# Helical attention by four heads at a time, and table fills issued behind the first weights

## The chip, the cores and the metric

One core of a Trainium2 chip runs the whole program in one launch. The metric is the device time in microseconds, the median of the runs. TensorE (PE) multiplies, and its weight loads (PEld) are instructions of their own; VectorE (DVE), ScalarE (ACT) and GpSimd (POOL) work on tiles in on-chip memory; SyncE (SP) issues most DMAs. Each engine takes its instructions in program order and waits on semaphores.

## The reference

Two layers work on 16 sequences of 256 tokens of 128 channels. Every step is a layer normalisation, a block, and a residual add. The blocks are: lookahead attention (16 heads of 64), a top-2 mixture of 8 experts, latent attention, the mixture again; then helical attention (16 heads of 8), a routed mixture, delta attention, and the routed mixture again. The helical block is, in short:

```
q, k, v = x @ Wq.T + bq, x @ Wk.T + bk, x @ Wv.T + bv            # 16 heads of 8
q_hel, k_hel = einsum(qh, Whel) + bhel, einsum(kh, Whel) + bhel  # 64 features: 32 pairs
qn, kn = l2norm of each pair, then scrambled along the sequence
attn = softmax(0.5 * (qh . kh) / sqrt(8) + 0.5 * (qn . kn) / 32)
out = (attn @ vh) @ Wo.T + bo
```

## The kernel before, in words

The program runs its blocks as phases, one after the other, with a barrier of all engines between them. Inside a phase each engine has a program of its own, and the order on each engine is written out by hand; loops are skewed, so that one pass (a turn) does different steps of several neighbouring turns.

**Start.** `load_and_constants` loads x and lets GpSimd build constants and `empty`, a tile with which slot tables in DRAM are filled for the mixtures later. The first layer normalisation follows. In `lookahead_attention` SP issues the four fills (L306, L308), then for each of 8 pairs of heads the weights `w` (L313) and `wo` (L315). TensorE's first projection (L363) needs `w` and `xs`, a copy that GpSimd makes.

**Mixtures.** `top2_mixture` (phases fa, fb: 71 tiles of 128 token slots) and `routed_mixture` (fc, fd: 39 tiles) loop over tiles that belong to one expert each. For a tile TensorE transposes the input (`turn_x`), multiplies it with the expert's first weights at an address read into a register (`up`, or `both`), transposes the hidden tile (`turn_h`) and multiplies it with the second weights (`lower`). Each of these has two waits: one on the input, one on the buffer that it writes.

**Helical attention.** The setup (phase ls) computes q and k by channel (`qk`), v by token (`v`), `stack` (for every half of the heads and every sequence, the scrambled pairs by side, on partitions by head and coordinate), and `helT`, the helical weights by pair of heads, zero outside the pair's rows. The loop (phase lm) has 64 turns; a turn does two sequences (`i`) for a pair of heads (`h`), four score matrices of 256 x 256. For each of the two units:

- `helical` (PE, L1758): four products of all 128 rows by 128 columns; `components` (DVE, L1887) adds the bias.
- `squares` (POOL, L1732, L1735), `clamp` (DVE, L1896), `inverse_root` (ACT, L1829, L1834): one over the norm.
- `units` (DVE, L1904): components times that, one multiplication for each head's 64 rows. The other 64 rows of `unit` hold 8 rows of q and k, put there by `features` (SP, L1715: a DMA for each head), and zeros, so that one product gives both parts of a score.
- `score` (PE, L1769): per head two products of 128 rows, 256 columns; `maximum` (DVE, L1914); `exps` (ACT, L1845) with the row sums read out of the accumulator.
- `turn` (PE, L1779): four transposes; `keep_turned` (ACT, L1853) copies them.
- `attend` (PE, L1790): per head four products with transposed probabilities as 128-column weights and 8 columns of v; `weigh` and `collect` (DVE, L1921, L1927) divide by the sum and write `heads`, by token.

A float32 product is two instructions (passes) on TensorE, a transpose one. The output stage (phase lo, `token_projection`) transposes `heads` chunk by chunk (L1980), copies (L1994), multiplies by Wo (L1985) and adds to the residual (L2008).

## Time and profile before

| what | value |
|---|---|
| median of 3 runs (lowest to highest) | 4413.18 us (4410.03 to 4414.11) |
| the profiled execution, its span | 4403.01 us, 4401.3 us |
| busy: PE, PEld | 3398.4 us (77%), 2798.6 us (64%) |
| busy: DVE, ACT, POOL | 2698.6 (61%), 1907.2 (43%), 1609.0 (37%) |
| mean granted TensorE clock | 0.881 |

Busy shares are means over phases with different limits, so the profile is read by phase. [...] Times in the rows are microseconds from the start of the span, unless marked ns. A row of the table by stage gives the stretch, its length, the busy time of PE, PEld, DVE, ACT and POOL with their instructions, the granted clock, the share of the DMA engines, and GB/s. In a timeline a row gives the start, the length from the first start to the last end, and the count of a run of equal instructions, with the idle time of the engine before it and what ended that. A group has its count, busy time, mean ns of one, and idle time before. A line of one operation has ns min/median/max and first to last start. `128*64` at a product are the rows and columns of its weights.

### The profile page before, as it was taken

To read this page: it belongs to the slowest core of one execution; us is meant where nothing else is said; L and a number is where in the kernel's file an instruction comes from. 1 tells how busy PE (TensorE), PEld (TensorE's weight loads), DVE (VectorE), ACT (ScalarE), POOL (GpSimd) and SP (SyncE) were. 2 spreads that over 40 slices of the span, in tenths; PEclk is the share of its full clock that TensorE was granted. 3 is DMA by queue.
4 is the path that set the end of the run, shared out by engine and by line. 5 is a ranking of instruction groups with operands and counts; after the bars stand their busy time and mean duration, and the time that the engine had idled before them with its cause. 6 is when DMAs were issued, how large, how long until landed. Compare 5 with 4: busy or idle time off the path is not lost. (4 is left out here: it accounts for less than half of the span.)

```text
span 4401.3 us, 91493 instructions
## 1 busy us (share of the span) xinstructions
PE 3398.4 (77%) x23484; PEld 2798.6 (64%) x23484; DVE 2698.6 (61%) x8449; ACT 1907.2 (43%) x5752; POOL 1609.0 (37%) x2825
## 2 busy tenths in 40 slices
PE   0999999999994649999983838999999685433176
PEld 0888888888883536777763616888888563322155
DVE  2566666666663365666661444777777255999954
ACT  0555555555551215555541324666666233211122
POOL 1222222222223734444435622333333051666633
PEclk6999999999995869999995969999999697766578
DMA  9000000000001220000002210000000121000003
GB/s 154 3 4 4 0 4 4 4 1 4 4 0 53 86 58 8 2 4 3 2 3 65 84 49 5 6 6 6 6 6 6 33 59 29 1 1 1 1 18 88
DMA packets 137483, 96.03 MB, mean 22 GB/s; under 512 B 21552, under 2 KB 127296, under 8 KB 137088
## 3 DMA queue, kind: packets, MB, share of 16 engines
q1 hardware_dynamic: 124160, 67.30, 6.9%
q0 software_dynamic: 13184, 27.19, 1.8%
q8 instruction: 49, 0.80, 0.1%
q14 instruction: 90, 0.74, 0.1%
HBM read 45.86 MB, written 43.87 MB: 20 GB/s over the span
## 5 line engine op out<-in xcount | busy, mean ns | idle before, releaser
L340 POOL TENSOR_TENSOR aa_prob<-aa_prob,aa_inv 128x128 f32<-128x128 f32 (+1 forms) x512 | 249.2, 508 | 991.5 <-DVE aa_inv L556 991.5
L363 PE MATMUL aa_proj<-aa_xs,aa_w 128*128 128x256 f32 x1280 | 362.3, 398 | 86.4 <-DMA aa_w<-in_L_attn_a_W_qkv 85.0
L471 ACT ACTIVATE aa_qkv<-aa_proj 128x512 f32<-128x512 f32 x384 | 229.4, 597 | 331.4 <-PE aa_proj L363 270.7
L650 POOL TENSOR_TENSOR ab_prob<-ab_prob,ab_inv 128x128 f32<-128x128 f32 (+1 forms) x512 | 248.8, 507 | 334.2 <-DVE ab_inv L805 327.5
L773 ACT ACTIVATE ab_prob<-ab_ps_score,ab_low 128x128 f32<-128x128 f32 (+1 forms) x512 | 211.7, 424 | 303.5 <-PE ab_ps_turn L707 301.5
L1845 ACT ACTIVATE lm_prob<-lm_ps_score,lm_low 128x256 f32<-128x256 f32 x512 | 237.7, 470 | 234.8 <-DVE lm_low L1914 160.5
L1790 PEld LDWEIGHTS lm_ps_out<-la_v,lm_probT 128*128 128x128 f32 x2048 | 253.3, 191 | 72.4 <-issue 66.1
L1732 POOL TENSOR_TENSOR lm_sq<-lm_comp 128x512 f32<-128x512 f32 x128 | 133.7, 1044 | 441.2 <-DVE lm_comp L1887 441.2
L363 PEld LDWEIGHTS aa_proj<-aa_xs,aa_w 128*128 128x128 f32 x1280 | 213.8, 191 | 118.8 <-issue 86.5
L529 DVE SCALAR_TENSOR_TENSOR aa_look<-aa_th_look,aa_ahead 128x384 f32<-128x384 f32 x256 | 183.2, 716 | 161.9 <-ACT aa_th_look L477 161.9
L2174 PE MATMUL dr_bank<-da_rT,da_spread 128*128 (+1 forms) x256 | 95.8, 462 | 240.6 <-ACT dr_RW L2192 232.9
L1769 PE MATMUL lm_ps_score<-lm_unit 128*128 128x256 f32 x1024 | 270.5, 387 | 5.5 <-DVE lm_unit L1904 5.5
L1790 PE MATMUL lm_ps_out<-la_v,lm_probT 128*128 (+1 forms) x2048 | 257.2, 252 | 19.0 <-issue 13.3
L2224 POOL TENSOR_TENSOR dr_toward<-dr_S,XN 128x64 f32<-128x64 f32 x512 | 180.8, 372 | 212.8 <-DVE dr_S L2253 150.5
L260 PE MATMUL n_turned<-ident,XN 128*128 128x128 f32 x256 | 55.6, 370 | 234.3 <-DVE XN L242 234.1
L799 DVE TENSOR_REDUCE ab_low<-ab_ps_score 128x1 f32<-128x128 f32 (+1 forms) x512 | 147.1, 349 | 141.3 <-PE ab_ps_score L700 141.3
L1914 DVE TENSOR_REDUCE lm_low<-lm_ps_score 128x2 f32<-128x512 f32 x256 | 176.4, 689 | 92.9 <-PE lm_ps_score L1769 90.9
L482 ACT ACTIVATE aa_th_su<-aa_look_su 128x384 f32<-128x384 f32 x256 | 125.7, 491 | 242.8 <-PE aa_look_su L407 242.8
L488 ACT ACTIVATE aa_prob<-aa_minus,aa_low 128x128 f32<-128x128 f32 (+1 forms) x512 | 225.4, 444 | 0.9 <-DVE aa_low L548 0.9
L2174 PEld LDWEIGHTS dr_bank<-da_rT,da_spread 128*128 128x128 f32 x256 | 58.7, 236 | 255.6 <-issue 245.9
L536 DVE SCALAR_TENSOR_TENSOR aa_gated<-aa_th_su,aa_look_su 128x384 f32<-128x384 f32 x256 | 141.8, 554 | 108.3 <-ACT aa_th_su L482 106.7
L1904 DVE TENSOR_TENSOR lm_unit<-lm_comp,lm_inv_n 64x512 f32<-64x512 f32 x256 | 201.4, 787 | 1.9 <-ACT lm_inv_n L1834 0.2
(507 smaller groups left out, 9960.3 us busy)
## 6 DMA issues: line engine op xcount, KB each, us to landing
rt_pairs<-rt_empty SPq DMA_DIRECT2D x2, 4615.0 KB, 36.4
rt_slots<-rt_empty SPq DMA_DIRECT2D x2, 2515.5 KB, 39.7
fa_xin<-rt_back SPq DMA_DIRECT2D x8, 512.0 KB, 7.3
fb_xin<-rt_back SPq DMA_DIRECT2D x8, 512.0 KB, 7.3
lm_unit<-la_qk SPq DMA_DIRECT2D x256, 16.0 KB
XN<-rt_back SPq DMA_DIRECT2D x8, 512.0 KB, 5.7
fa_xin<-rt_pairs SPq DMA_DIRECT2D x1, 3315.0 KB
fb_xin<-rt_pairs SPq DMA_DIRECT2D x1, 3315.0 KB
```

Of the source, the lines that this page charges most:

```text
L340: ins = nc.gpsimd.tensor_tensor(prob[:, h, a:b], prob[:, h, a:b], inv[:, h, t:t + 1].broadcast_to([P, b - a]), ALU.mult)
L363: ins = nc.tensor.matmul(proj[:, i * SEQ:(i + 1) * SEQ], w[:, m, :], xs[:, k, :], start=True, stop=True)
L471: nc.scalar.activation(qkv[:, k, j, :, :].rearrange("p a b -> p (a b)"), proj[:], ACT.Copy, scale=SCALE if j == 0 else 1.0).then_inc(kept, 1)
L488: nc.scalar.activation(prob[:, h, a:b], minus[:, h, a:b], ACT.Exp, bias=low[:, h, t:t + 1], scale=-1.0, accum_out=total[:, h, t:t + 1]).th ...
L529: nc.vector.scalar_tensor_tensor(out=look[:, h, :], in0=th_look[:, h, :], scalar=1.0, in1=ahead[:], op0=ALU.add, op1=ALU.mult).then_inc(lo ...
L650: ins = nc.gpsimd.tensor_tensor(prob[:, h, a:b], prob[:, h, a:b], inv[:, h, t:t + 1].broadcast_to([P, b - a]), ALU.mult)
L773: nc.scalar.activation(prob[:, h, a:b], ps_score[:, h, a:b], ACT.Exp, bias=low[:, h, t:t + 1], accum_out=total[:, h, t:t + 1]).then_inc(ex ...
L1769: ins = nc.tensor.matmul(ps_score[:, h, c * SEQ:(c + 1) * SEQ], unit[:, j, i, h, 0, c, :], unit[:, j, i, h, 1, :, :], start=True, stop=True)
L1790: ins = nc.tensor.matmul(ps_out[:, i, (2 * h + s) * HD:(2 * h + s + 1) * HD], probT[:, h, t, s * P:(s + 1) * P], v[:, bass.ds((n % BATCH) ...
L1845: nc.scalar.activation(prob[:, h, s, :], ps_score[:, h, s * SEQ:(s + 1) * SEQ], ACT.Exp, bias=low[:, h, s:s + 1], accum_out=totals[:, i, h ...
L1904: ins = nc.vector.tensor_tensor(unit[rows, j, i, h], comp[rows, j, i], inv_n[rows, j, i].unsqueeze(2).broadcast_to([64, 2, 2, HALF]), ALU. ...
L2224: nc.gpsimd.tensor_tensor(toward[:, :, part], S[:, :, part], WV[:, half, :, part, j], ALU.add).then_inc(toward_ok, 1)
```

## The change

- In `lookahead_attention` SP issues the fills after `w` and `wo` of the first pair of heads.
- In the mixtures' tile loops `turn_x` waits for arrival only at the first tile of each part, and the waits of `turn_x`, `up` (`both`) and `turn_h` on the buffer that they write go.
- Helical attention takes four heads of one sequence in a turn (`u`); there are 64 turns as before, and the lag of the skewed loop is 5 for 3. `helT` has two halves for eight pairs. SP stages one sequence of `stack` (`stage`, every second turn, one buffer), and `helical` takes four products of 32 rows by 256 columns. `unit` holds two heads of 64 rows without zeros; the 8 rows of q and k go into `feat`, 32 rows for each head. `score` adds 8 products of 64 rows and 8 of 32 rows into four banks. `attend` uses v as weights: 8 values and 24 ones (`vq`, GpSimd), so that the output lies by channel, with the row sums beneath; its outputs stand in four groups of 32 partitions. ScalarE copies them (`keep_out`), SP scatters outputs and sums by 8 DMAs a turn (`outputs`). `exps` no longer sums. Of the four copies of transposes VectorE takes one.
- The output stage takes one over the sums as exp(-ln) on ScalarE, multiplies on VectorE, and multiplies by Wo without transposes.

```diff
# lookahead_attention, SP's queue
-     for slots in rt.slots2:
-         sp.dma_start(slots.rearrange("(j p) c -> p j c", p=P), empty[:]).then_inc(emptied, 16)
-     for slots in rt.slots:
-         sp.dma_start(slots.rearrange("(j p) c -> p j c", p=P), empty[:, 0:rt.tiles, 0:rt.ROW]
-                      ).then_inc(emptied, 16)
      for p in turns(sp, PAIRS):
          reached(sp, projected, 3 * BATCH * p)
          sp.dma_start(w[:], w_dram[:, :, bass.ds(p * P, P)]).then_inc(w_in, 16)
          reached(sp, y_mm, BATCH * p)
          sp.dma_start(wo[:], W_out[bass.ds(p * P, P), :]).then_inc(wo_in, 16)
+         if isinstance(p, int):
+             for slots in rt.slots2:
+                 sp.dma_start(slots.rearrange("(j p) c -> p j c", p=P), empty[:]).then_inc(emptied, 16)
+             for slots in rt.slots:
+                 sp.dma_start(slots.rearrange("(j p) c -> p j c", p=P), empty[:, 0:rt.tiles, 0:rt.ROW]
+                              ).then_inc(emptied, 16)
      sp.wait_ge(emptied, 64)
# top2_mixture, TensorE (routed_mixture: the same four waits)
  def turn_x(j):
-     pe.wait_ge(arrived[part_of(j)], 16)
-     reached(pe, x_ok, j - 1)
+     if j == PARTS[part_of(j)][0]:
+         pe.wait_ge(arrived[part_of(j)], 16)
      nc.tensor.transpose(ps_t[:, j % 2, 0:P], xin[:, j, 2:P + 2], sh.ident[:]).then_inc(x_mm, 1)
  def up(j):
      owners[j] = nc.tensor.value_load(owner[0:1, j:j + 1], min_val=0, max_val=E - 1)
      pe.wait_ge(x_ok, j + 1)
-     reached(pe, bias_ok, j - 1)
      nc.tensor.matmul(ps_up[:, j % 2, 0:F], xT[:, j % 2, :],
                       w1[:, bass.ds(owners[j], 1), :].rearrange("p a c -> p (a c)"),
                       start=True, stop=True).then_inc(up_mm, 1)
  def turn_h(j):
      pe.wait_ge(bias_ok, j + 1)
-     reached(pe, h_ok, j - 1)
      for i in range(2):
...
# helical_attention, setup
+ UNITS = 4
-     helT = ph.sb("helT", [P, PAIRS, 2, P])
+     helT = ph.sb("helT", [P, 2, 2, P])
-     heads = sh.XN
+     heads, totals = sh.XN[:].rearrange("p t c -> p (t c)"), sh.XNT
-                 for g in range(1, 5):
-                     turn(g)
+                 turn(1)
...
# helical_attention, the loop (lm): its new lines
+ def features(half, b, r):
+     m = 2 * BATCH * half + 2 * b + r
+     reached(sp, score_mm, UNITS * (m - 1))
+     for u in range(UNITS):
+         head = 8 * half + 4 * r + u
+         sp.dma_start(feat[32 * u:32 * u + HD, r, :, :], qk[head * HD:(head + 1) * HD, :, bass.ds(b * SEQ, SEQ)]
+                      ).then_inc(feat_ok[r], 16)
+ def outputs(half, b, r):
+     o = 2 * BATCH * half + 2 * b + r
+     sp.wait_ge(out_ok, o + 1)
+     for u in range(UNITS):
+         head = 8 * half + 4 * r + u
+         for buf, row in ((heads, 32 * u), (totals, 32 * u + HD)):
+             sp.dma_start(buf[head * HD:(head + 1) * HD, bass.ds(b * SEQ, SEQ)],
+                          outT[row:row + HD, r, :]).then_inc(moved[r], 16)
+ def stage(n):
+     reached(sp, hel_mm, 2 * n)
+     sp.dma_start(staged[:], stack[:, :, bass.ds(n, 1), :].rearrange("p a z s -> p a (z s)")
+                  ).then_inc(staged_ok, 16)
+ def step(half, b, last=False):
+     for r in range(2):
+         if not isinstance(b, int) or b >= 2:
+             outputs(half, b - 2, r)
+         elif half > 0:
+             outputs(half - 1, b + BATCH - 2, r)
+         features(half, b, r)
+         if r == 0 and not last:
+             stage(half * BATCH + b + 1)
...
# GpSimd
+ def body(m, j):
+     q, w = m - 1, m - 4
+     reached(pool, out_mm, m - 5)
+     if live(q, TURNS):
+         squares(q, 1 - j, 0)
+         squares(q, 1 - j, 1)
+     if live(w, TURNS):
+         values(w, j)
...
# TensorE
+ def attend(o, j):
+     pe.wait_ge(vq_ok, o + 1)
+     pe.wait_ge(kept, 3 * o + 3)
+     pe.wait_ge(kept_too, o + 1)
+     pe.wait_ge(comp_ok, min(2 * o + 9, 2 * TURNS) if isinstance(o, int) else 2 * o + 9)
+     for t in range(2):
+         for u in range(UNITS):
+             ins = nc.tensor.matmul(ps_out[32 * u:32 * u + 32, :], vq[:, j, t, u, :], probT[:, u, t, :],
+                                    start=t == 0, stop=t == 1)
+     ins.then_inc(out_mm, 1)
+ def score(m, j):
+     for i in range(2):
+         pe.wait_ge(unit_ok, 2 * m + i + 1)
+         reached(pe, exp_ok, 8 * (m - 1) + 4 * i + 4)
+         for c in range(2):
+             for h in range(2):
+                 rows = slice(64 * h, 64 * h + 64)
+                 nc.tensor.matmul(ps_score[:, 2 * i + h, c * SEQ:(c + 1) * SEQ], unit[rows, j, i, c, 0:P],
+                                  unit[rows, j, i, :, P:SEQ], start=c == 0, stop=False)
+     pe.wait_ge(feat_ok[j], 16 * UNITS * (m // 2 + 1))
      for c in range(2):
+         for u in range(UNITS):
+             rows = slice(32 * u, 32 * u + 32)
+             ins = nc.tensor.matmul(ps_score[:, u, c * SEQ:(c + 1) * SEQ],
+                                    feat[rows, j, 0, c * P:(c + 1) * P], feat[rows, j, 1, :],
+                                    start=False, stop=c == 1)
+             if c == 1:
+                 ins.then_inc(score_mm, 1)
+ def turn(o, u):
+     pe.wait_ge(exp_ok, 8 * o + 2 * u + 2)
+     if u == 0:
+         reached(pe, kept, 3 * o - 1)
+     elif u == 1:
+         reached(pe, kept, 3 * o)
+     elif u == 2:
+         pe.wait_ge(kept, 3 * o + 1)
+     else:
+         pe.wait_ge(kept_too, o + 1)
+     for t in range(2):
+         for c in range(2):
+             ins = nc.tensor.transpose(ps_turn[:, u % 2, t * SEQ + c * P:t * SEQ + (c + 1) * P],
+                                       prob[:, u, c, t * P:(t + 1) * P], sh.ident[:])
+     ins.then_inc(turned, 1)
+ def helical(m, j):
+     pe.wait_ge(wh_ok, m // (2 * BATCH) + 1)
+     pe.wait_ge(staged_ok, 16 * (m // 2 + 1))
+     reached(pe, comp_ok, 2 * m)
+     reached(pe, out_ok, m - 4)
+     for c in range(2):
+         for i in range(2):
+             rows = slice(32 * (2 * j + i), 32 * (2 * j + i) + 32)
+             ins = nc.tensor.matmul(ps_hel[:, i, c * SEQ:(c + 1) * SEQ], wh[rows, c, :],
+                                    staged[rows, :, :],
+                                    start=True, stop=True)
      ins.then_inc(hel_mm, 1)
  def body(m, j):
+     a, o, w = m - 3, m - 4, m - 5
+     if live(w, TURNS):
+         attend(w, 1 - j)
+     if live(a, TURNS):
+         score(a, 1 - j)
+     if live(o, TURNS):
+         turn(o, 0)
+         turn(o, 1)
+     if live(m, TURNS):
+         helical(m, j)
+     if live(o, TURNS):
+         turn(o, 2)
+         turn(o, 3)
+ skewed(pe, TURNS, LAG, body)
...
# ScalarE
+ def exps(a, u):
+     act.wait_ge(low_ok, UNITS * a + u + 1)
+     reached(act, turned, UNITS * (a - 1) + u + 1)
+     for c in range(2):
+         nc.scalar.activation(prob[:, u, c, :], ps_score[:, u, c * SEQ:(c + 1) * SEQ], ACT.Exp,
+                              bias=low[:, u, c:c + 1]).then_inc(exp_ok, 1)
+ def keep_turned(o, u):
+     act.wait_ge(turned, UNITS * o + u + 1)
+     reached(act, out_mm, o)
+     nc.scalar.activation(probT[:, u].rearrange("p t s -> p (t s)"), ps_turn[:, u % 2, :],
+                          ACT.Copy).then_inc(kept, 1)
+ def keep_out(w, j):
+     act.wait_ge(out_mm, w + 1)
+     reached(act, moved[j], 16 * 2 * UNITS * (w // 2))
+     nc.scalar.activation(outT[:, j, :], ps_out, ACT.Copy).then_inc(out_ok, 1)
  def body(m, j):
+     r, a, o, w = m - 1, m - 3, m - 4, m - 5
      if live(r, TURNS):
          inverse_root(r, 1 - j)
+     if live(w, TURNS):
+         keep_out(w, 1 - j)
+     if live(o, TURNS):
+         keep_turned(o, 0)
+     if live(a, TURNS):
+         for u in range(UNITS):
+             exps(a, u)
+     if live(o, TURNS):
+         keep_turned(o, 2)
+         keep_turned(o, 3)
+ skewed(act, TURNS, LAG, body)
...
# VectorE
+ def keep_turned(o):
+     dve.wait_ge(turned, UNITS * o + 2)
+     reached(dve, out_mm, o)
+     nc.vector.tensor_copy(probT[:, 1].rearrange("p t s -> p (t s)"), ps_turn[:, 1, :]).then_inc(kept_too, 1)
...
+ def units(r, j, i):
+     dve.wait_ge(inv_ok, r + 1)
+     reached(dve, score_mm, UNITS * (r - 1))
+     nc.vector.tensor_tensor(unit[:, j, i], comp[:, j, i],
+                             inv_n[:, j, i].unsqueeze(1).broadcast_to([P, 2, SEQ]), ALU.mult
+                             ).then_inc(unit_ok, 1)
...
  def body(m, j):
+     r, a, o = m - 1, m - 3, m - 4
+     if live(r, TURNS):
+         clamp(r, 1 - j)
+     if live(a, TURNS):
+         maximum(a, 0)
+         maximum(a, 1)
+     if live(o, TURNS):
+         keep_turned(o)
+     if live(a, TURNS):
+         maximum(a, 2)
+         maximum(a, 3)
+     if live(m, TURNS):
+         components(m, j, 0)
+         components(m, j, 1)
      if live(r, TURNS):
          units(r, 1 - j, 0)
          units(r, 1 - j, 1)
+ skewed(dve, TURNS, LAG, body)
...
# output stage (lo), in place of token_projection
+ @block.scalar
+ def _(act):
+     for c in range(CH):
+         cols = slice(c * 512, (c + 1) * 512)
+         reached(act, inv_ok, c - 1)
+         nc.scalar.activation(logs[:, c % 2, :], totals[:, cols], ACT.Ln).then_inc(log_ok, 1)
+         act.wait_ge(log_ok, c + 1)
+         nc.scalar.activation(totals[:, cols], logs[:, c % 2, :], ACT.Exp, scale=-1.0).then_inc(inv_ok, 1)
+ @block.vector
+ def _(dve):
+     for c in range(CH + 1):
+         if c < CH:
+             cols = slice(c * 512, (c + 1) * 512)
+             dve.wait_ge(inv_ok, c + 1)
+             nc.vector.tensor_tensor(heads[:, cols], heads[:, cols], totals[:, cols], ALU.mult
+                                     ).then_inc(normed, 1)
+         if c > 0:
+             dve.wait_ge(y_mm, c)
+             dve.wait_ge(shifted, c)
+             x = sh.X[:, 4 * c - 4:4 * c, :]
+             nc.vector.tensor_tensor(x, x, bank[:, (c - 1) % 2, :].rearrange("p (t c) -> p t c", t=4), ALU.add
+                                     ).then_inc(added, 1)
+ @block.tensor
+ def _(pe):
+     for c in range(CH):
+         pe.wait_ge(normed, c + 1)
+         reached(pe, added, c - 1)
+         for i in range(4):
+             ins = nc.tensor.matmul(bank[:, c % 2, i * P:(i + 1) * P],
+                                    heads[:, (4 * c + i) * P:(4 * c + i + 1) * P], woT[:], start=True, stop=True)
```

## Rows read from the trace of the kernel before

**Rows 1.** The table by stage: the start, and the helical loop.

```profile
0.00:112.00 112.00, 6.84 (x32) 4.65 (x32) 25.62 (x75) 6.30 (x10) 15.12 (x32) 0.67 0.90 153
...
2697.00:3423.00 726.00, 706.53 (x5068) 627.17 (x5068) 516.82 (x952) 457.34 (x1403) 252.40 (x257) 1.00 0.03 6
```

**Rows 2.** The timeline of the start.

```profile
35.08 18.18 SPq L306 DMA_DIRECT2D rt_pairs<-rt_empty  x2
...
91.08 13.89 SPq L313 DMA_DIRECT2D aa_w<-in_L_attn_a_W_qkv  x1
...
112.44 2.05 PE L363 MATMUL aa_proj<-aa_xs,aa_w 128*128 128x256 f32 x4 [78.69 <-DMA aa_w<-in_L_attn_a_W_qkv]
```

**Rows 3.** The DMA issues: count, KB each, median us to landing.

```profile
fa_w<-in_L_ffn_W SPq DMA_DIRECT2D x1, 1024.0 KB, 5.4
...
ab_w<-in_L_attn_b_w_kv_up SPq DMA_DIRECT2D x8, 128.0 KB, 2.5
...
ls_hel<-in_L_attn_a_Whel SPq DMA_DIRECT2D x32, 2.0 KB, 1.9
```

**Rows 4.** Groups of the helical loop, 2750 to 3400 us.

```profile
L1769 PE MATMUL lm_ps_score<-lm_unit 128*128 128x256 f32 x913 | 239.6, 385 | 0.0
L1790 PE MATMUL lm_ps_out<-la_v,lm_probT 128*128 x1824 | 229.0, 252 | 17.5 <-issue 12.5
...
L1845 ACT ACTIVATE lm_prob<-lm_ps_score,lm_low 128x256 f32<-128x256 f32 x456 | 211.7, 470 | 211.9 <-DVE lm_low L1914 141.3 <-DVE lm_inv L1921 70.6
...
L1914 DVE TENSOR_REDUCE lm_low<-lm_ps_score 128x2 f32<-128x512 f32 x228 | 157.1, 689 | 79.4 <-PE lm_ps_score L1769 77.6
...
L1732 POOL TENSOR_TENSOR lm_sq<-lm_comp 128x512 f32<-128x512 f32 x114 | 118.6, 1041 | 403.4 <-DVE lm_comp L1887 403.4
...
L1735 POOL TENSOR_TENSOR lm_n<-lm_sq 128x256 f32<-128x256 f32 x114 | 106.1, 930 | 16.3
```

**Rows 5.** The timeline of one turn in the helical loop.

```profile
3107.99 1.03 PE L1769 MATMUL lm_ps_score<-lm_unit 128*128 128x256 f32 x4
...
3110.30 0.96 PE L1790 MATMUL lm_ps_out<-la_v,lm_probT 128*128 x8
```

**Rows 6.** The timeline of TensorE in the first attention.

```profile
1001.29 0.60 PE L389 MATMUL aa_ps_score<-aa_qkv 64*128 64x256 f32 x4
1001.72 0.60 PE L393 MATMUL aa_term_turn<-aa_qkv 64*128 64x256 f32 x4
...
1008.85 0.65 PE L423 MATMUL aa_ps_out<-aa_probT,aa_qkv 128*64 128x256 f32 x4
1009.33 0.39 PE L426 MATMUL aa_ps_out<-aa_probT,aa_qkv 128*64 128x128 f32 x4
```

**Rows 7.** SP's queue: the feature DMAs' line, and a load of the setup.

```profile
L1715 SPq DMA_DIRECT2D lm_unit<-la_qk x256: 707/710/847, 2689.3 to 3403.2; - x128
L1715 SPq FUSED_REGOPS  x192: 46/58/136, 2699.5 to 3403.1; - x192
...
2617.53 0.58 SPq L1589 DMA_DIRECT2D la_bias<-in_L_attn_a_bhel  x1
```

**Rows 8.** Groups of the helical setup, 2615 to 2690 us.

```profile
L1668 ACT ACTIVATE la_helT<-ls_bank 128x512 f32<-128x512 f32 x4 | 2.2, 594 | 1.0 <-PE ls_bank L1614 1.0
```

**Rows 9.** The timeline of the output stage behind the loop.

```profile
3428.25 0.60 ACT L1994 ACTIVATE lo_srcT<-lo_bank 128x512 f32<-128x512 f32 x1 [3.44 <-PE lo_bank L1980]
...
3431.01 0.69 DVE L2008 TENSOR_TENSOR X<-X,lo_ps_y 128x512 f32<-128x512 f32 x1 [4.75 <-PE lo_ps_y L1985]
...
3434.63 0.69 DVE L2008 TENSOR_TENSOR X<-X,lo_ps_y 128x512 f32<-128x512 f32 x1 [2.93 <-PE lo_ps_y L1985]
```

**Rows 10.** The timeline of one tile in the first top-2 mixture.

```profile
1515.90 0.30 PEld L1000 LDWEIGHTS fa_ps_up<-fa_w,fa_xT 128*128 128x128 f32 x2 [0.25 <-issue]
```

**Rows 11.** Stretches of the delta stage: PE busy, granted clock, DMA, GB/s.

```profile
3760.00:3764.00 4.00, 3.48 (x17) 1.00 0.01 2
...
3768.00:3772.00 4.00, 0.00 (x0) 0.50 0.00 0
```

More of the change, by code:

```diff
@@ L49, in skewed, with skewed_part @@
         body(n, n % unroll)
+def skewed_part(eng, lo, hi, body):
+    head = 6 if lo == 0 else 0
+    for n in range(lo, lo + head):
+        body(n, n % 2)
+    with eng.Fori((lo + head) // 2, hi // 2) as m:
+        for k in range(2):
+            body(2 * m + k, k)
 def live(n, steps):
@@ L1603, in _ @@
                                                     channel_multiplier=1).then_inc(picked, 1)
-                blocks = [raw[:, i, :] for i in range(4)] + [hel[:, p, c, :] for p in range(PAIRS) for c in range(2)]
+                blocks = [raw[:, i, :] for i in range(4)] + [hel[:, half, c, :] for half in range(2) for c in range(2)]
                 @block.tensor
@@ new lines, in _ @@
+                    sp.wait_ge(bare, 1)
+                    stage(0)
+                    for half in range(2):
+                        step(half, 0)
+                        step(half, 1)
+                        with sp.Fori(2, BATCH - 1) as b:
+                            step(half, b)
+                        step(half, BATCH - 1, half == 1)
+                    for b in range(BATCH - 2, BATCH):
+                        for r in range(2):
+                            outputs(1, b, r)
+                    for r in range(2):
+                        sp.wait_ge(moved[r], 16 * 2 * UNITS * (TURNS // 2))
@@ L1734, in squares @@
                         pool.wait_ge(sq_ok, n + 1)
[L1735 to L1746 removed]
+                        nc.gpsimd.tensor_tensor(n2[:, j, i], sq[:, i, 0, :], sq[:, i, 1, :], ALU.add).then_inc(n2_ok, 1)
```

297 lines of the change are left out of this document (78 added, 219 removed).

## The prediction

> **What bounds the kernel now.** I read the table by stage first, since the chain of waits that the page gives only follows the last few per cent of the span. In it the helical loop keeps TensorE busy 706.5 of 726 us at granted clock 1.00, while VectorE, ScalarE and GpSimd are far from full [rows 1]: there the instruction stream of TensorE is the time. The first 112 us of the span are the opposite: TensorE is busy 6.8 us, the DMA engines 0.90 [rows 1]. The timeline of the start says why: the four fills of the slot tables go out from 35.1 on, the first attention weights behind them at 91.1, and the first projection matmul, at 112.4, has waited 78.7 us for them [rows 2].
>
> **The fills behind the first weights.** Nothing in front of the weights is left on SP's queue at 35.1. Their 384 KB lie between a 128 KB load (2.5 us to landing) and one of 1024 KB (5.4 us) [rows 3]: 2.5 + 2.9 x 256/896 = 3.3 us, with the semaphore the first matmul stands at about 39. The term is 112.4 - 39 = -73 us. The fills now run under the first attention pair, whose engines read on-chip tensors only; the next weights are asked for after a whole pair, long after about 120, when the fills end. Bounds: -74, and -60 if the weights' own issue still takes the 13.9 us that it took in the crowded queue [rows 2].
>
> **The helical loop, what TensorE has to do.** 228 maxima, four in a turn, make 57 turns in a window of 650 us: 11.40 us a turn [rows 4]. Its TensorE work: 16 score passes (each product is two instructions), 32 passes of the attend (weights of 128 columns for 8 moving columns), 16 transposes and 16 helical passes: the score's 912 and the attend's 1824 over 57 in [rows 4]; the other two have 912 as well. Four score passes span 1.03 with the last lasting 0.38, so one takes 0.217; eight attend passes span 0.96 with the last 0.25, so one takes 0.10 to 0.11 [rows 5], and the other two kinds I count alike. That is 3.5 + 3.5 + 1.8 + 1.8 = 10.6 of 11.4 us.
> After the change the scores are 8 products of 64 rows in pairs and 8 of 32 rows in fours; the attend is 8 products of 256 columns in fours (32-column groups), the helical products 4 of 32 rows in pairs. For pairs the trace has rows: four 64-row passes of 256 columns start 0.43 before the next line's, and the four 64-column passes 0.48 [rows 6], which is what one product alone takes with full rows (2 x 0.217). So pairs cost one. For fours no row stands here; the bounds are one (full overlap) and two (they run as pairs). I take one, since pairs lose nothing: S = 4 x 0.43 + 2 x 0.43, with 0.1 for a change of grouping twice and 0.17 to the last result = 2.9; A (attend) = 2 x 0.43 + 0.1 = 1.0; helical 0.9; transposes 1.8. The sum is 6.6, so TensorE no longer is the bound and the order of waits must be followed.
> [...]
>
> **What is late next.** Three loops close over the turn.
> Loop 1, TensorE to ScalarE and back: the attend stands ahead of the next score on TensorE, and waits for ScalarE's last two copies of transposes, which stand behind all eight exponentials. From the end of S: VectorE does two maxima, its new copy, two maxima, 5 x 0.69 [rows 4] and 0.14 to start = 3.6; ScalarE's last pair of exponentials follows 0.17 later, 0.47 each [rows 4] or overlapping (the accumulator reads between them go), then two copies of 0.6 [rows 8]: 5.5 to 5.9; A and S: 9.4 to 9.8 us. A tail of 0.1 to 0.2 for semaphores is in it. VectorE itself loses the split multiplications (4 to 2) and gains a copy: 6.6 us busy, hidden.
> Loop 2, SP's queue: a turn issued 4 DMAs; now it issues 4 of features, 8 that scatter outputs and sums, and half a stage of the stack. A feature DMA of 8 rows takes 0.71 and its register work 0.06 [rows 7], with a gap 0.8. An output DMA is 8 rows of one run, not shown; its bounds are the small 32-row load (0.58) [rows 7] and the feature DMA. 8 x (0.64 to 0.81) + 4 x 0.8 + 0.3 + 0.3 for waits = 8.9 to 10.3.
> Loop 3, over two turns: the one staging buffer. Its DMA stands behind 8 outputs and 4 features, and those wait for the copy of the attend; the helical product waits for it; the path goes on through the bias add, GpSimd's two squares and two sums, the clamp, the two roots on ScalarE and, behind them, the next copy of the attend. 12 DMAs 8.4 to 9.8, stage 0.5, landing about 2 (1.9 for the small loads of 2 KB [rows 3]; none on chip has a row), helical 1.1, bias 0.7, GpSimd 2 x (1.04 + 0.93 + 0.15) = 4.2 [rows 4], clamp 0.5, roots 1.4, copy 0.5: 19.3 to 20.7, or 9.7 to 10.4 a turn.
> The three lie together and touch: the exponentials of the third and fourth head need the prob buffers that the last two transposes read, and these stand behind the helical product, so when loop 3 makes that late, loop 1 is longer too. So T lies towards the upper ends: I take 10.1, with 9.4 to 10.8 as bounds.
> The loop as a whole: now from the first feature DMA at 2689.3 [rows 7] to the first copy of the output stage at 3428.3 [rows 9], 739 us. After: the lag grows from 3 to 5 turns. Before the first score come two memsets and a stage (4.5 us) and three helical products, two of which wait for the squares and roots of the turn before (about 8 each): 20. Behind the last score come loop 1's 5.5, A, the copy, 8 output DMAs and a landing: 16, the last S 2.9 and 0.6 to the next stage. So 63 T + 39.5 = 676, a term of -63 (-107 at 9.4, -19 at 10.8).
>
> **The rest.** Setup: of four groups of head blocks one is left; three copies with their transposes, each copy 0.6 [rows 8], -2 (0 to -3). Output stage: a chunk went through transposes, a copy, and products in 3.62 us (from one add to the next, 3431.01 to 3434.63) [rows 9], 8 of them. Now ScalarE does a logarithm and an exponential (1.3), VectorE a product and an add (2 x 0.69 = 1.4), TensorE the same products; 8 x 1.4 plus a fill and drain of 5 is 17 of 29: -12 (-7 if GpSimd's adds slow VectorE, to -15).
> Expert loops: of some eight waits a tile on TensorE four go. They waited for nothing that is late; but each tile has a gap of 0.25 before its first weight load that no semaphore explains ("issue") [rows 10]. If the queue's own instructions make it, waits removed shrink it: for 2 x 71 tiles I take 0.08, for 2 x 39 tiles 0.05, -15 in all; ends 0 (the register load makes the gap) and -40 (the whole gap goes).
>
> **Sum.** -73 - 63 - 2 - 12 - 15 = -165 on the profiled execution of 4403.0 (span 4401.3), 4238. That execution lies 10.2 below the median of 4413.2, so the forecast is 4248. All low ends give -239, 4174; all high ends -86, 4327.
>
> **Rivals.**
> (a) Slower: TensorE's clock. Each turn TensorE now stands idle some 2.6 us between the last transpose and the attend, once the maxima and exponentials set the pace. [...] 7%.
> (b) Fours run as pairs: S and A take 0.87 more each, loop 1's 9.8 becomes T = 11.5, the loop 764, +25; total 4336. For it: no row of four. Against: the pairs lose nothing. 12%.
> (c) SP's queue dearer than its rows: outputs written to rows at changing addresses at 1 us each make 8 + 3.8 = 12 a turn; the loop 795, total 4367. Against: all 256 feature DMAs, at fixed and at changing addresses, last 0.71 to 0.85 [rows 7]. 6%.
> (d) The fills do not free the start, because another load still holds the weights: 4248 + 73 = 4321. The timeline shows none. 4%.
>
> **How the numbers follow.** The forecast has 71%. About 9 us (0.2%) either way is what a measurement of this kernel can tell from no change. Cases (b) to (d) are still faster; slower is (a), 7%; the same is where clock and queue trouble meet, 2%; faster 91%. The range takes in the ends of the sum, (d) and (b): 4180 to 4345; (a) and (c) stay out.
>
> **What would show it.** The first projection matmul near 39 us; the helical loop's maxima every 2.5 us on average, its length near 676; on TensorE 32-row passes in fours starting 0.43 to 0.45 a four; the granted clock above 0.95 there; SP issuing almost without a break; adds in the output stage 1.4 apart; the gap of 0.25 shorter. Wrong it is if a turn takes over 10.8 us, with the cause read from what the attend, the score and the helical product wait for: copies (loop 1), features or stage (SP), or long passes (clock, fours).

## The result, and the profile after

The changed kernel takes 4302.7 us (median; 4299.9 to 4306.6), the kernel before 4412.0 (4410.0 to 4414.1): ratio 0.9753, 95% interval 0.9736 to 0.9770. That is 109 us less, inside the range of 4180 to 4345, but a third short of the forecast of 4248.

The span of the profiled execution falls from 4401.3 to 4303.4 us, by 97.9 (the profiled execution of before lies 9 us below its median, so the medians differ by more). From landmarks in both traces, first start to first start:

| stage | forecast | measured, us |
|---|---|---|
| start: first projection matmul, 112.4 to 39.7 | -73 | -72.7 |
| expert loops: 105.3, 106.2, 69.7, 70.6 to 94.3, 95.4, 68.2, 68.3 | -15 | -25.6 |
| helical setup, from its first copy of q to the loop: 66.0 to 61.2 | -2 | -4.8 |
| helical loop: 739.0 to 747.9 | -63 | +8.9 |
| output stage, to the next mixture's first product: 72.1 to 60.9 | -12 | -11.2 |
| delta stage, first to last step: 430.9 to 442.2 | 0 | +11.3 |
| all else | 0 | -3.8 |

One term carries the miss, the loop (72 us); a stage whose code the change does not touch adds 11. That the total stands in the range is no merit of the loop's term, which was to lie between -107 and -19: the range is wide, and the fills carry most of the gain.

The start, in the timeline after (start, length, operation), which answers to [rows 2]: the weights go out first, and the matmul follows 4.6 us later while the fills are still being issued.

```profile
35.09 0.61 SPq L318 DMA_DIRECT2D aa_w<-in_L_attn_a_W_qkv  x1
...
36.43 24.58 SPq L323 DMA_DIRECT2D rt_pairs<-rt_empty  x2
...
39.71 2.05 PE L374 MATMUL aa_proj<-aa_xs,aa_w 128*128 128x256 f32 x4 [5.96 <-DMA aa_w<-in_L_attn_a_W_qkv]
```

The helical loop, where [rows 1] showed TensorE full at clock 1.00. First the loop as a whole, then stretches of one turn (columns as in the table by stage: length, busy PE, PEld, DVE, ACT, POOL, granted clock as a share of full speed, DMA, GB/s):

```profile
2700.00:3250.00 550.00, 420.63 (x3526) 282.09 (x3527) 342.73 (x490) 298.89 (x685) 215.16 (x246) 0.86 0.08 18
...
2903.74:2905.31 1.57, 1.56 (x17) 0.53 (x17) 1.25 (x2) 0.00 (x0) 1.57 (x2) 0.62 0.08 14
2905.31:2908.31 3.00, 3.00 (x20) 2.25 (x16) 0.43 (x1) 0.87 (x2) 1.48 (x3) 0.63 0.10 17
2908.31:2909.39 1.08, 1.08 (x19) 0.73 (x17) 0.00 (x0) 0.67 (x2) 0.00 (x0) 1.00 0.43 121
2909.39:2912.60 3.21, 3.18 (x28) 2.39 (x24) 3.01 (x6) 2.47 (x7) 0.00 (x0) 1.00 0.03 8
2912.60:2914.87 2.27, 0.00 (x1) 0.01 (x1) 2.27 (x4) 2.13 (x6) 1.29 (x2) 0.89 0.05 11
2914.87:2916.73 1.86, 1.86 (x17) 0.59 (x17) 1.28 (x2) 0.00 (x0) 1.86 (x2) 0.50 0.04 9
```

The reader is to see a clock that changes inside a turn: full from the 32-row scores (2908.31) to the last transpose, then 2.3 us in which TensorE has nothing to do, then a mean of 0.50 to 0.63 for the attend and the 64-row scores. Of the 21 stretches of 1 us from 2900 to 2921, each shows 1.00 or 0.50 but three in which the clock changes (0.56, 0.74, 0.68). So a mean of 0.50 to 0.63 says that 0.50 stands there for about three quarters of the time or more, and that is where the loop is serial. The timeline of that turn, TensorE, VectorE and ScalarE together:

```profile
2903.74 1.63 PE L1813 MATMUL lm_ps_hel<-lm_probT,lm_vq 128*32 128x256 f32 x16 [2.34 <-ACT lm_probT L1904]
2905.31 3.08 PE L1824 MATMUL lm_ps_score<-lm_unit 64*128 64x256 f32 x16
2908.31 1.15 PE L1830 MATMUL lm_ps_score<-lm_feat 32*128 32x256 f32 x16
2909.39 1.09 PE L1848 MATMUL lm_ps_turn<-ident,lm_prob 128*128 128x128 f32 x8
2909.59 1.29 DVE L1934 TENSOR_REDUCE lm_low<-lm_ps_score 128x2 f32<-128x512 f32 x2 [2.37 <-PE lm_ps_score L1830]
2910.57 3.18 ACT L1898 ACTIVATE lm_prob<-lm_ps_score,lm_low 128x256 f32<-128x256 f32 x8
2913.63 1.10 ACT L1904 ACTIVATE lm_probT<-lm_ps_turn 128x512 f32<-128x512 f32 x2
2914.87 1.93 PE L1813 MATMUL lm_ps_hel<-lm_probT,lm_vq 128*32 128x256 f32 x16 [2.30 <-ACT lm_probT L1904]
2916.73 3.79 PE L1824 MATMUL lm_ps_score<-lm_unit 64*128 64x256 f32 x16
...
2921.86 1.09 PE L1848 MATMUL lm_ps_turn<-ident,lm_prob 128*128 128x128 f32 x8
```

This is loop 1 of the prediction, link by link: attend, scores, maxima, exponentials, the two copies, attend. From the first maximum to the next attend are 5.28 us (forecast 5.5 to 5.9). From the attend to the first transpose are 5.65, and 6.99 in the turn after it, where 3.9 had been counted. A turn is 11.25 us on average: (747.9 - 39)/63, with the 39 us of fill and drain as forecast. What waits, in 600 us of the loop (us in all, times, longest):

```profile
PE lm_ps_hel L1813 <- ACT lm_probT L1904: 122.8, 53, 2.3
...
PE lm_ps_hel L1860 <- DMA lm_staged<-la_stack: 17.5, 10, 1.8
...
SPq L1733 <- ACT lm_outT L1910: 45.0, 44, 3.1
```

### The profile page after: what moved, and what is told of

Same layout as the page of the kernel before. It is cut to its first block and busy times, and to the rows that moved or that the text cites. A ratio compares the mean times of both kernels' runs of the same rounds, so it can differ in the third digit from the quotient of the medians.

```text
span 4303.4 us, 87712 instructions
## 1 busy us (share of the span) xinstructions
PE 3207.1 (75%) x22928; PEld 2524.5 (59%) x22928; DVE 2627.0 (61%) x8135; ACT 1840.7 (43%) x5245; POOL 1635.4 (38%) x2885
## 5 line engine op out<-in xcount | busy, mean ns | idle before, releaser
L1778 POOL TENSOR_TENSOR lm_sq<-lm_comp 128x512 f32<-128x512 f32 x128 | 161.2, 1259 | 398.7 <-DVE lm_comp L1945 392.4
L1934 DVE TENSOR_REDUCE lm_low<-lm_ps_score 128x2 f32<-128x512 f32 x256 | 164.2, 683 | 152.8 <-PE lm_ps_score L1830 152.8
L1898 ACT ACTIVATE lm_prob<-lm_ps_score,lm_low 128x256 f32<-128x256 f32 x512 | 200.1, 480 | 17.8 <-PE lm_ps_turn L1848 14.3
L1813 PE MATMUL lm_ps_hel<-lm_probT,lm_vq 128*32 128x256 f32 x1024 | 96.2, 508 | 148.1 <-ACT lm_probT L1904 139.5
L1824 PE MATMUL lm_ps_score<-lm_unit 64*128 64x256 f32 x1024 | 191.1, 534 | 5.0 <-ACT lm_prob L1898 5.0
L270 PEld LDWEIGHTS n_turned<-ident,XN 128*128 128x128 f32 x256 | 37.5, 184 | 252.2 <-DVE XN L252 252.2
L1824 PEld LDWEIGHTS lm_ps_score<-lm_unit 64*128 64x128 f32 x1024 | 135.6, 271 | 70.6 <-issue 47.1
```

What stands on the lines that cost most here:

```text
L1778: nc.gpsimd.tensor_tensor(sq[:, i], comp[:, j, i], comp[:, j, i], ALU.mult).then_inc(sq_ok, 1)
L1824: nc.tensor.matmul(ps_score[:, 2 * i + h, c * SEQ:(c + 1) * SEQ], unit[rows, j, i, c, 0:P], unit[rows, j, i, :, P:SEQ], start=c == 0, stop ...
L1898: nc.scalar.activation(prob[:, u, c, :], ps_score[:, u, c * SEQ:(c + 1) * SEQ], ACT.Exp, bias=low[:, u, c:c + 1]).then_inc(exp_ok, 1)
L1934: nc.vector.tensor_reduce(low[:, u, :], ps_score[:, u, :].rearrange("p (c t) -> p c t", c=2), AX.X, ALU.max, negate=True).then_inc(low_ok, 1)
```

## The experiments

Each stands against the kernel before on its chip. "Loop" is from the first DMA of the helical loop to the first operation of the output stage; "turn" is (loop - 39)/63; "clock" is the granted clock within the loop. Loop and delta stage are read from one execution each, the ratio from the medians of several, with an interval of 7 us either way: three loops that are 10 to 13 us shorter (helical last, stage first, SP written out) do not show in it.

| run | median us | ratio, interval | loop | turn | clock | delta stage |
|---|---|---|---|---|---|---|
| changed kernel | 4302.7 | 0.9753, 0.9736-0.9770 | 747.9 | 11.25 | 0.86 | 442.2 |
| filler | 4272.9 | 0.9700, 0.9684-0.9717 | 714.7 | 10.7 | 0.96 | 441.3 |
| half of the scores first | 4274.6 | 0.9707, 0.9691-0.9724 | 716.3 | 10.75 | 0.91 | 441.4 |
| helical last | 4294.6 | 0.9752, 0.9736-0.9768 | 735.3 | 11.05 | 0.89 | 440.9 |
| without helical part | 4298.9 | 0.9762, 0.9745-0.9778 | 738.3 | - | 1.00 | 430.5 |
| stage first | 4296.0 | 0.9754, 0.9738-0.9771 | 738.0 | 11.1 | 0.85 | 441.2 |
| filler, stage, copy | 4244.9 | 0.9640, 0.9624-0.9656 | 687.1 | 10.3 | 0.96 | 441.5 |
| half, stage, copy | 4242.4 | 0.9631, 0.9615-0.9647 | 684.8 | 10.25 | 0.91 | 441.6 |
| delta shifted | 4293.4 | 0.9750, 0.9734-0.9766 | 747.7 | 11.25 | 0.86 | 431.4 |
| SP written out | 4294.4 | 0.9752, 0.9734-0.9769 | 737.3 | 11.1 | 0.85 | 441.7 |
| all opened | 4164.8 | 0.9456, 0.9440-0.9473 | 615.8 | 9.15 | 0.99 | 431.5 |

**Filler: is it the clock?**

```diff
+ # TensorE, behind turn(o, 3)
+ pe.wait_ge(exp_ok, 8 * a + 2)
+ for k in range(14):
+     nc.tensor.transpose(ps_score[:, 0, 0:P], sh.ident[:], sh.ident[:])
```

> The changed kernel with 14 transposes of the identity added on TensorE behind the last turn of each pass, into a score bank whose exponentials are done; nobody reads them. In the changed kernel a turn of the helical loop lasts 11.26 us: TensorE stands idle 2.3 us ahead of the attend, the attend then takes 1.6 to 1.9 us, the 64-row scores 3.1 to 3.8, the 32-row ones 1.15 to 1.5, and the granted clock is 0.79 to 0.90. Theory C (clock): these products are slow because the idle time lets the clock fall. With the gap filled (14 x 0.136 = 1.9 us) the clock stays above 0.95, the attend takes 1.0, the 64-row scores 1.8, the 32-row ones 0.9, and the turn falls by 2 us until SP's queue (12 and a half DMAs of 0.70 to 0.75) sets it at 9.2 to 9.7; the loop of 748 us becomes 630 to 660, the total 4190 to 4215. Theory I (the split products are slow in themselves: row groups that change, gaps of 0.3 to 0.8 between weight loads that no semaphore explains): products as long as before, the turn 11.2 to 11.4, total 4295 to 4310. If the clock is not held, the 14 transposes take twice as long and delay the attend by 1.3: 12.5 a turn, 4380.

4272.9 us. The products behave as theory C says: one turn in the timeline, filler first, and two waits in 500 us of the loop:

```profile
2913.23 1.69 PE L1882 MATMUL lm_ps_score<-ident 128*128 128x128 f32 x14
2915.73 1.07 PE L1813 MATMUL lm_ps_hel<-lm_probT,lm_vq 128*32 128x256 f32 x16 [0.81 <-ACT lm_probT L1908]
2916.73 2.00 PE L1824 MATMUL lm_ps_score<-lm_unit 64*128 64x256 f32 x16
2918.66 1.15 PE L1830 MATMUL lm_ps_score<-lm_feat 32*128 32x256 f32 x16
```

```profile
PE lm_ps_hel L1860 <- DMA lm_staged<-la_stack: 47.3, 23, 3.1
...
PE lm_ps_hel L1813 <- ACT lm_probT L1908: 28.2, 37, 0.8
```

Work that nobody reads makes the attend 1.07 for 1.63 to 1.93, the 64-row scores 2.00 for 3.08 to 3.79, and the whole kernel faster. Theory I falls. This turn, in which nothing waits for the staged stack, lasts 9.80 us (the next attend starts at 2925.53): the upper end of what loop 1 was forecast to take. But on average only half a microsecond a turn is gained, where 2 were expected: the helical product now waits for the staged stack, 47 of 500 us. The next loop stands close behind.

**Half of the scores first.**

```diff
- attend(w, 1 - j)
- score(a, 1 - j)
+ score(a, 1 - j, True)     # heads 0, 1: 64-row products
+ attend(w, 1 - j)
+ score(a, 1 - j, False)    # heads 2, 3, then the 32-row products
```

> The changed kernel with the first two heads' 64-row scores moved ahead of the attend on TensorE: they need only units made two turns earlier and the exponentials of two heads, not ScalarE's last two copies. Both theories: the loop TensorE - VectorE - ScalarE loses half of the 64-row scores and the idle time shrinks from 2.3 to about 1 us. Theory C: the clock rises above 0.95 too, attend 1.0, 32-row scores 0.9, and the turn of 11.26 falls to what SP's queue takes, 9.2 to 9.7: total 4190 to 4215. Theory I: only the 1.6 to 1.9 us of the moved half go, the rest stays slow, 9.5 to 9.8 a turn, total 4200 to 4220; the products' durations tell the two apart (32-row scores 1.15 to 1.5 at granted clock 0.8 to 0.9, or 0.9 at 1.0). A third theory, that GpSimd slowing VectorE (units 1.21 us each where one alone takes 0.68) makes the loop late through the units: nothing changes, 4303.

4274.6 us. The third theory falls, and the clock comes to 0.91, not above 0.95 as theory C had it. The loop over ScalarE is shorter, and it ends at the same 10.75 as with the filler, waiting longer for the same DMA:

```profile
PE lm_ps_hel L1862 <- DMA lm_staged<-la_stack: 76.5, 23, 3.8
...
PE lm_ps_hel L1813 <- ACT lm_probT L1908: 36.9, 32, 1.3
```

Two edits of different kind that stop at one value say that the value belongs to a third thing.

**Helical products last.**

```diff
- helical(m, j)
  turn(o, 2)
  turn(o, 3)
+ helical(m, j)
```

> The changed kernel with the helical products moved behind the last two turns of transposes on TensorE. No work goes; the 1.1 us of helical products now stand in the gap ahead of the attend, which shrinks to about 1.2 in one piece, and the other 1.1 may open elsewhere. Theory C, if one long gap is what the clock falls for: attend 1.0 to 1.2, 64-row scores below 2.5, turn 10 to 10.5, total 4225 to 4255. Theory C, if the share of idle time in the turn counts: turn 11.0 to 11.3, total 4290 to 4305. Theory I: the same 4300. Rival: the helical result comes 1.1 later, so bias, squares, clamp and roots do, and ScalarE's roots delay the first copy: turn up to 12, total up to 4350.

4294.6 us, a turn of 11.05: the second of the cases that were named for theory C. The clock is 0.89, and the 64-row passes are 477 ns on average, where those of the changed kernel are 527 and those of the filler's run, at 0.96, are 389.

**Without the helical part.**

```diff
  # the function helical_attention as in the kernel before; fills and mixtures as changed
```

> The kernel before with the fills behind the first weights and the dropped waits in both mixtures, and the helical attention as it was before, setup and output stage too. From the two traces by stage: start -72.7, expert loops -11.0 and -10.8 (71 tiles each) and -1.5 and -2.3 (39 each), together -98, so 4310 to 4317. Then the whole helical part brings only about -10 (its setup -5, its loop +9, its output stage -11), and the 11 us by which the delta stage is longer in the trace of the changed kernel belong to something else. Rival: the delta stage's 11 us are a consequence of the helical part; then this kernel's delta stage shows 431 us between its first and its last step, not 442, and the total is 4300 to 4305.

4298.9 us: the rival, just below its 4300. Its delta stage is 430.5 us, so the 11 us belong to the helical part. Against this run, the helical rewrite with all its parts gains nothing that can be told (0.9753 and 0.9762, intervals that overlap): the fills and the dropped waits are all of the change's gain that can be told.

**The staging DMA first.**

```diff
  # SP, in step(): for r == 0
- features(half, b, r)
- stage(half * BATCH + b + 1)
+ stage(half * BATCH + b + 1)
+ features(half, b, r)
```

> The changed kernel with SP's order altered alone: the DMA that stages the stack goes ahead of the four feature DMAs of its turn, 3.3 us earlier. With the filler, and with half of the scores first, a turn stopped at 10.8 us with the helical product waiting for this DMA (52 and 87 us in 51 turns), where SP's 9.3 us had been expected; in the changed kernel it waits 18 us in 53 turns. Theory L (two loops in a row: the one over TensorE and ScalarE, long through the clock, binds the changed kernel at 11.26, the staging loop lies close behind at 10.75): this edit alone takes only the 18 us of waits, the turn stays at 10.9 to 11.2, clock 0.85 to 0.89, total 8 to 20 us below the changed kernel. Theory D (staging is what bounds the changed kernel): the turn falls below 10.3, total 60 us lower.

4296.0 us, a turn of 11.1: theory L, and theory D falls; of the 8 to 20 us that theory L named, the ratio shows nothing. The waits for the DMA are gone, and what they had hidden shows instead (500 us of the loop):

```profile
PE lm_ps_hel L1813 <- ACT lm_probT L1904: 106.5, 46, 2.3
...
PE lm_ps_hel L1860 <- ACT lm_outT L1910: 3.2, 12, 0.3
```

**Filler, and the staging loop opened.**

```diff
  # the filler, stage ahead of features, and on ScalarE:
- inverse_root(r, 1 - j)
- keep_out(w, 1 - j)
+ keep_out(w, 1 - j)
+ inverse_root(r, 1 - j)
```

> The changed kernel with the 14 filler transposes, the staging DMA ahead of the features, and on ScalarE the copy of the attend's output ahead of the two roots, which wait 3.7 us a turn for the clamp. Theory L: with the clock held and the staging loop opened, the turn is that of the loop TensorE - ScalarE with full-speed products: attend 1.0 to 1.2, scores 2.9 to 3.3, then 5.4: 9.3 to 10.0, or SP's queue at 9.3 to 9.7; the loop of the helical stage 640 to 675, total 4205 to 4240 where the filler alone had 4273. Rival: the turn stays above 10.5 since GpSimd's squares and VectorE's units slow each other (the chain bias, squares, clamp, roots is the bound): total above 4260.

4244.9 us, a turn of 10.3: 5 us above the range. The rival falls. SP's own waits in 500 us tell what binds now; there are hardly any:

```profile
SPq L1723 <- PE lm_ps_score L1830: 0.8, 1, 0.8
```

**Half of the scores first, and the staging loop opened.** The two edits of the last two diffs with the half of the scores in place of the filler.

> The changed kernel with half of the 64-row scores ahead of the attend, the staging DMA ahead of the features and the copy of the attend's output ahead of the roots; no filler. Theory L: both loops are opened, so the turn falls to SP's queue, 9.3 to 9.7, if the clock comes to 0.95 or more with TensorE busy 6.6 of 9.5 us; 640 to 650 for the loop, total 4195 to 4215. If the clock stays at 0.90 as it was with half of the scores first alone, attend and the rest of the scores cost 1 us more and the turn is 9.8 to 10.3, total 4215 to 4250. Rival (units and squares as the bound): above 4260.

4242.4 us, the second case that was named (the clock stays at 0.91), with SP again without a break. SP's timeline shows two prices for the same DMAs. Two turns in the loop over sequences, whose addresses come from registers, and two that are written out between the halves of the heads (the staging DMA marks every second turn):

```profile
2734.48 0.72 SPq L1739 DMA_DIRECT2D lm_staged<-la_stack  x1
2735.42 3.30 SPq L1723 DMA_DIRECT2D lm_feat<-la_qk  x4
2738.93 0.72 SPq L1733 DMA_DIRECT2D XN<-lm_outT  x1
...
2745.37 3.34 SPq L1723 DMA_DIRECT2D lm_feat<-la_qk  x4
2749.20 0.72 SPq L1733 DMA_DIRECT2D XN<-lm_outT  x1
...
2755.65 0.72 SPq L1739 DMA_DIRECT2D lm_staged<-la_stack  x1
...
2902.76 0.72 SPq L1739 DMA_DIRECT2D lm_staged<-la_stack  x1
...
2920.89 0.71 SPq L1739 DMA_DIRECT2D lm_staged<-la_stack  x1
```

21.17 us for two turns in the loop, 18.13 written out: 10.6 and 9.1 a turn.

**The delta stage shifted.**

```diff
+ for _ in range(24):
      dve.wait_ge(r_ok, HD)     # VectorE, ahead of the delta stage's loop; once before, so 23 more
```

> The changed kernel with 24 waits that are already fulfilled put on VectorE ahead of the loop of the delta stage, so that its code lies 24 instructions further on; nothing else. In the changed kernel's trace VectorE stands still 1.5 us for no semaphore at the third instruction of each of six turns of that loop, 9.8 us in all, and the stage is 442 us from its first to its last step; in the kernel before, and with the helical attention as before, it does not and the stage is 431. Theory: the place of the loop's code decides (the instructions behind its start are fetched late); shifted, the stalls at that place go, the stage is 431 to 433, total 8 to 12 us below the changed kernel. Rival: the stall comes from the data (buffers that lie elsewhere) or from the state that the helical stage leaves: the stage stays 441 to 443.

The delta stage is 431.4 us, as it was before the change. The total, 0.9750, can't be told from 0.9753, whose intervals are 7 us wide on either side; the stage's length is what tells. In the changed kernel's timeline (VectorE, the start of one turn of the loop) the second instruction of `dr_S`, the fourth of the turn, waits for nothing that the profile shows; shifted, the stalls at that place are gone (the second view: VectorE's waits for no semaphore in the stage):

```profile
3755.43 0.44 DVE L2311 TENSOR_TENSOR dr_away<-dr_RW,dr_O 128x64 f32<-128x64 f32 x2 [3.14 <-ACT dr_RW L2256]
3755.79 0.22 DVE L2317 TENSOR_TENSOR dr_S<-dr_toward,dr_away 128x64 f32<-128x64 f32 x1
3757.53 0.22 DVE L2317 TENSOR_TENSOR dr_S<-dr_toward,dr_away 128x64 f32<-128x64 f32 x1 [1.52 <-issue]
```

```profile
DVE dr_prod L2321 <- issue: 2.3, 14, 0.2
```

The rival falls, since neither the data nor the helical stage changed; the run with all opened, which has the same shift, shows 431.5 too. The DMA view shows one more difference: on the queue that carries instructions, from 3 us before the start of such a turn to 4 us behind it, three packets move in the changed kernel (the second at 3755.73, just before VectorE stands still) and two in the shifted one, and so in each of the six turns. For which engine they are the view does not say.

**SP's loop written out, alone.**

```diff
- with sp.Fori(2, BATCH - 1) as b:
+ for b in range(2, BATCH - 1):
      step(half, b)
```

> The changed kernel with SP's loop over the sequences written out, so that its DMAs have fixed addresses; nothing else. In the run with half of the scores first SP issues without a break, 10.5 us a turn in its loop, but 9.1 us where the turns are written out (between the halves of the heads). Theory L: SP is not what binds the changed kernel (it waits 38 of 500 us), the loop over TensorE and ScalarE at the lower clock is: the turn stays at 11.0 to 11.2, total 0 to 20 us below the changed kernel (4296 by its ratio on this chip). Rival: SP's queue binds: the turn falls to 9.8 or less, total near 4210.

4294.4 us: theory L. In 450 us of the loop SP now waits 97.5 us, where it waited 35.9 in the changed kernel, and TensorE waits for ScalarE as before (92.7 there):

```profile
PE lm_ps_hel L1813 <- ACT lm_probT L1904: 92.4, 40, 2.3
...
SPq L1733 <- ACT lm_outT L1910: 97.5, 41, 3.8
```

**All opened.** Half of the scores first, the staging DMA first, the copy ahead of the roots, SP's loop written out, and the shift.

> The changed kernel with half of the 64-row scores ahead of the attend, the staging DMA ahead of the features, the attend's copy ahead of the roots (together 4242), SP's loop written out, and the 24 waits ahead of the delta stage's loop. If SP at 10.5 us a turn was what bound that kernel, the turn is now 9.1 to 9.5 (SP again, or the loop TensorE - ScalarE at about 8.5 to 9.5), the loop 612 to 640 instead of 685; the delta stage 431 instead of 442: total 4160 to 4190. Rival: something else holds it at 10.4 (units and squares, the clock): total 4225 to 4235 from the delta stage alone.

4164.8 us, 0.9456 of the kernel before (0.9440 to 0.9473): it beats both kernels. The loop and one turn of TensorE in it:

```profile
2700.00:3150.00 450.00, 371.18 (x3539) 244.03 (x3536) 341.79 (x494) 297.58 (x689) 214.94 (x246) 0.99 0.10 22
```

```profile
2902.76 1.14 PE L1824 MATMUL lm_ps_score<-lm_unit 64*128 64x256 f32 x8
2905.17 1.07 PE L1813 MATMUL lm_ps_hel<-lm_probT,lm_vq 128*32 128x256 f32 x16 [1.27 <-ACT lm_probT L1908]
2906.17 1.14 PE L1824 MATMUL lm_ps_score<-lm_unit 64*128 64x256 f32 x8
2907.24 1.15 PE L1832 MATMUL lm_ps_score<-lm_feat 32*128 32x256 f32 x16
2908.31 1.09 PE L1850 MATMUL lm_ps_turn<-ident,lm_prob 128*128 128x128 f32 x8
```

No filler is needed: TensorE pauses 1.27 us ahead of the attend, does its work within 9.15 us, and the clock is 0.99. What bounds this turn was not tried.

**One and two of the dropped waits put back** (one timed execution each, in the top-2 mixture).

```diff
  pe.wait_ge(x_ok, j + 1)
+ reached(pe, bias_ok, j - 1)          # first run: ahead of up's product
```

```diff
+ pe.wait_ge(arrived[part_of(j)], 16)  # second run: ahead of turn_x, every tile
+ reached(pe, x_ok, j - 1)
```

> The changed kernel with one of the four dropped waits put back in the top-2 mixture: the one of the first product on the buffer that it writes, which stands directly ahead of its weight load. The trace has 1.50 us a tile before, with 0.24 idle ahead of that load that no semaphore explains, and 1.35 and 0.03 after. If each wait costs its own share of the queue, this one brings back a quarter: 1.39 a tile, 5 us over both phases. If only what stands directly ahead of the load counts, all of it comes back: 1.50, 22 us. If the waits on arrival or of the transposes were the cost: 1.35, nothing.

> The changed kernel with two of the four dropped waits put back in the top-2 mixture, those of the transpose of the input on arrival and on its buffer. The one wait put back before left the first and last transpose of a phase 96.0 and 96.5 us apart, where they are 94.3 and 95.4 in the changed kernel and 105.3 and 106.2 before; GpSimd's scatter (0.97 a tile and 0.30 to issue) needs 1.27 of a tile's 1.35 us now. If each wait costs its share (0.28 us from TensorE's fastest tiles of 1.22 to the 1.50 of before, 0.07 each) and the first is hidden behind the scatter, two make TensorE's tile 1.36 to 1.38: 96 to 98 us a phase. If these two are what cost in the kernel before: 104 to 106. If only all four together do: 94 to 96.

4299.0 and 4298.3 us; a phase takes 96.0 and 96.5 us with the one, 96.4 and 94.1 with the two, where unchanged mixtures in the other runs take 93.2 to 96.4. So neither makes a difference that can be told. The groups of the weight load behind the gap of [rows 10], for the changed kernel and for the run with one wait (count, busy, mean, idle before; in the kernel before, 124 loads had 14.7 us of idle time before them):

```profile
L1010 PEld LDWEIGHTS fa_ps_up<-fa_w,fa_xT 128*128 128x128 f32 x127 | 19.0, 188 | 3.7 <-issue 1.6
```

```profile
L1011 PEld LDWEIGHTS fa_ps_up<-fa_w,fa_xT 128*128 128x128 f32 x124 | 18.5, 188 | 5.9 <-issue 4.6
```

The one wait brings a part of the gap back in some tiles. GpSimd's scatter, 0.97 and 0.30 to issue in a tile of 1.35, may cover it; that is argued, not shown. The wait of `turn_h` was not tried alone; how the 0.15 us a tile divides over the four stays open.

## Why the prediction was right and wrong

- **Fills: right.** 39 forecast, 39.71 measured.
- **Output stage: right,** -11.2 for -12. Its first and last add stand 10.56 us apart, 1.5 each (forecast 1.4), where [rows 9] had 3.62; the timeline of VectorE:

```profile
3340.34 0.69 DVE L2017 TENSOR_TENSOR X<-X,lo_bank 128x512 f32<-128x512 f32 x1 [0.49 <-PE lo_bank L2026]
...
3350.90 0.69 DVE L2017 TENSOR_TENSOR X<-X,lo_bank 128x512 f32<-128x512 f32 x1 [0.51 <-PE lo_bank L2026]
```

- **Setup: right in kind,** -4.8 for -2. Of it 1.2 lie in the setup's own work, the rest ahead of the loop's first DMA, which had waited until VectorE had cleared `unit` (to 2689.3) and now waits for GpSimd to clear `feat` (to 2587.2).
- **Expert loops: right in kind, mis-sized.** -25.6 for -15. "for 2 x 71 tiles I take 0.08": it was 0.15, since there the gap went nearly whole; in the routed mixtures it was 0.05 (3.8 us over 78 tiles), as forecast.
- **Helical loop: wrong by 72 us; the step that failed first is loop 1's "A and S: 9.4 to 9.8 us".** It was counted in passes at full speed. The prediction saw the idle 2.6 us and named the clock as rival (a), but the sum has no price for a clock that is low for a part of the turn. That came: the pause was 2.3 us, the granted clock behind it 0.50 to 0.63, and 5.65 to 6.99 us for A and S stood in place of 3.9. The filler shows the cause: same products, same order, clock 0.96, and the attend takes 1.07, the 64-row scores 2.00. It takes back 33 of the 72 us (747.9 to 714.7). The other 39 (714.7 for 676) are loop 3, below.
- **S was also counted 0.3 short at full clock.** The 64-row scores take 1.93 us from start to start in the filler's run, the 32-row ones 1.07 with all opened, and the first maximum starts 0.20 behind them: 3.2, for 2.9. Sixteen 32-row passes in 1.07 run at 16 x 0.217 / 1.07 = 3.2 times the speed of single passes. The full overlap of four that the sum took is not reached, with or without its 0.1 for a change of grouping (0.97 to 1.07, for 0.86). Rival (b), fours at the speed of pairs, fell.
- **Loops 2 and 3: named rightly, and sized too small.** All three were said to "lie together and touch". The staging loop stood at 10.7, where the forecast had 9.7 to 10.4 and T = 10.1: with the clock held by the filler, the changed kernel's loop still takes 715 us. Its term "12 DMAs 8.4 to 9.8" came to 10.27 (2738.93 to 2749.20, with half of the scores first and the staging loop opened), and its stage to 0.72 for 0.5; the two would make up the 0.3 a turn by which it passed its upper end. SP's queue stood at 10.3 to 10.6, for 8.9 to 10.3. In the same rows an output takes 0.81, the upper of its bounds, a feature DMA 0.88 to 0.96 for 0.8, and a stage 0.94 for 0.6. By fixed addresses SP's queue takes 1.5 us a turn less, so the prediction's term was right for those. With the staging loop opened, beside the filler or the moved half, the helical loop takes 685 to 687 us, near the 676; that is another kernel than the one that was forecast.
- **The signs named ahead.** A turn over 10.8 us was to prove the forecast wrong, and did; the clock was 0.86 and not above 0.95, and SP waited 45 of 600 us. A four of 32-row products took 0.54 at full clock (1.07 for two), which was to be 0.43 to 0.45.
- **Rivals.** (a) was right in place, since the clock fell (0.86 in the loop, where it had been 1.00), and wrong in what it was to decide: the kernel is 2.5% faster, not slower; (c) overstated SP's cost (12 a turn), though the place was right; (d) fell.
- **Not in the sum: the delta stage, +11.3.** Shown to hang on where the loop's code lies, since 24 waits in place of one ahead of it take it away.

## What to carry over

When an edit takes work from a full TensorE, price the pauses that it opens: here 2.3 us of idle time a turn let the clock fall (0.86 in the loop, 0.96 with the pause filled) just where the loop was serial, and the products saved came back as slower products. Count the loops that close over a turn, and open them together: by the ratios, times 4405 us, the filler or the moved half alone gave 20 to 23 us, the staging DMA or SP's addresses alone nothing that can be told, and the moved half, the staging DMA, the copy, SP's addresses and the shift together 131. And compare stages that were not touched, too.
